# Graph attention and spectral diffusion over a 0/1 adjacency: four units of a row block share one transposed word, and two bits per edge are stored

### What is the reference?

```python
in_fts = inlayer2 @ W1.T
logits = adj * ((in_fts @ w2 + b2)[:, None] + (in_fts @ w3 + b3)[None, :])
coefs = softmax(leaky_relu(logits, 0.01) - 1e9 * (1 - (adj > 0)), axis=1)
x = layernorm(x + coefs @ x)                              # layer 0
x_spec = adj.T @ (x * mass[:, None])                      # layer 1
x = layernorm(x + adj @ (exp_of_eigenvalues * x_spec))
```

### What does the change do?

A label is now two bits, and unit k of a row block owns bits 2k and 2k+1 of the byte. ScalarE scales unit k to 3 << 2k; VectorE compares two units at once into 1 or 2, merges the four units' comparison bytes and the four units' edge bytes (three operations each), and one AND gives the labels of the whole row block. There is one group of four transposes and one copy from PSUM for a row block, and the masks are cut out by a shift and an AND. The edge bytes of a row block, 256 KB, go to DRAM. Stage 2's operands are now cut by VectorE from the bits in SBUF (the two halves of the word are read in turn, and joined in its fourth group), in another order of the groups; stage 3 is as before. A row's sums leave PSUM through four ScalarE operations with the row factors as scale, and ScalarE does the last normalising step. At the start the x loads stand ahead of the adjacency loads, which wait for the f rows' transfers.

```diff
-            def edge_bytes(ib, k, fresh=False):
...
-                act.activation(a8[:, at, :], stage[:, at, :], ACT.Copy, scale=float(EDGE_BITS)).then_inc(a8_ready, 1)
+            def edge_bytes(r, k):
...
+                act.activation(a[:, SLOT[k], :], stage[:, k, :], ACT.Copy, scale=float(3 << 2 * k)
+                               ).then_inc(a_ready, 1)
+            def bank_out(r, par, fresh=False):
+                act.wait_ge(transposed, r + 1)
...
+                act.activation(lt[:, par, :], tp_u16[par], ACT.Copy).then_inc(lt_ready, 1)
+            def sums_out(ib, par, first=False):
+                one = bass.ds(ib, 1)
+                act.wait_ge(multiplied, U * ib + U)
...
+                for k, (m, f, h) in enumerate(((0, row_pos, 0), (1, row_neg, 0), (0, row_pos, 1), (1, row_neg, 1))):
+                    last = act.activation(parts[:, k, :], acc(par, m)[:, h * ZL:(h + 1) * ZL], ACT.Copy,
+                                          scale=f[:, h, one])
+                last.then_inc(evicted, 1)
+            def row_block(ib, par, last, first, reuse):      # ScalarE
+                sums_out(ib - 1, 1 - par, first)
+                for k in (0, 2):
+                    if last < 1:
+                        edge_bytes(ib + 2, k)
+                if last < 2:
+                    bank_out(ib + 1, 1 - par)
+                if last < 1:
+                    edge_bytes(ib + 2, 1)
+                deviation(ib - 1)
+                if last < 1:
+                    edge_bytes(ib + 2, 3)
+                normalised(ib - 1, 1 - par, reuse)
...
+            def compare(r, j, fresh=False):
...
+                dve.tensor_scalar(c, f2row[:, 2 * j * UW:2 * (j + 1) * UW], nf1[:, bass.ds(r, 1)], 1.0,
+                                  ALU.is_gt, ALU.add).then_inc(c_step, 1)
+            def merge_c(r, j, fresh=False):
...
+                dve.scalar_tensor_tensor(dst, c_w[:, 1, :], 2, c_w[:, 0, :], ALU.logical_shift_left, ALU.bitwise_or
+                                         ).then_inc(c_step, 1)
+            def merge_all_c(r):
...
+                dve.scalar_tensor_tensor(t_w, c_w[:, 0, :], 4, t_w, ALU.logical_shift_left, ALU.bitwise_or
+                                         ).then_inc(c_step, 1)
+            def merge_a(r, j):
...
+                dve.tensor_tensor(a_w[:, 2 * j, :], a_w[:, 2 * j, :], a_w[:, 1, :], ALU.bitwise_or
+                                  ).then_inc(a_merged, 1)
+            def merge_all_a(r):
...
+                dve.tensor_tensor(a_w[:, 1, :], a_w[:, 0, :], a_w[:, 2, :], ALU.bitwise_or).then_inc(a_merged, 1)
+            def label(r, fresh=False):
...
+                dve.tensor_tensor(l_w, t_w, a_w[:, 1, :], ALU.bitwise_and).then_inc(l_ready, 1)
+            def bit_to_sign(dst, src, bit):
+                if bit <= 6:
+                    return dve.tensor_scalar(dst, src, 6 - bit, BIT, ALU.logical_shift_left, ALU.bitwise_and)
+                return dve.tensor_scalar(dst, src, bit - 6, BIT, ALU.logical_shift_right, ALU.bitwise_and)
+            def masks(r, k, par, fresh=False):
...
+                bit_to_sign(m_w[:, 0, k % 2, :], lt_w[:, par, :], 2 * k + 1)
+                bit_to_sign(m_w[:, 1, k % 2, :], lt_w[:, par, :], 2 * k).then_inc(masks_ready, 1)
+            def finish(ib, par, step):
...
+                    dve.wait_ge(evicted, ib + 1)
+                    dve.tensor_tensor(parts[:, 0:2, :], parts[:, 0:2, :], parts[:, 2:4, :], ALU.add).then_inc(fin, 1)
+                elif step == 1:
+                    dve.tensor_tensor(u, u, parts[:, 1, :], ALU.add).then_inc(fin, 1)
...
+            def row_block(ib, par, last, first=False):       # VectorE; last is 0 in the loop
+                masks(ib, 1, par)
+                merge_a(ib + 1, 1); merge_c(ib + 1, 1); merge_all_a(ib + 1)
+                fin_of(0)
+                merge_all_c(ib + 1)
+                fin_of(1)
+                masks(ib, 2, par)
+                fin_of(2)
+                label(ib + 1)
+                fin_of(3, 4, 5)
+                masks(ib, 3, par)
+                fin_of(6)
+                compare(ib + 2, 0)
+                fin_of(7)
+                merge_c(ib + 2, 0)
+                fin_of(8)
+                merge_a(ib + 2, 0)
+                masks(ib + 1, 0, 1 - par)
+                compare(ib + 2, 1)
+                fin_of(9, 10)
+            def piece(n, k):
...
+                bit_to_sign(piece_w[:, k % RING], src, 2 * (n % (G // 2)) + 1).then_inc(piece_ready, 1)
+            def join_halves(k):
...
+                dve.tensor_scalar(dst, dst, EVEN_BITS, None, ALU.bitwise_and).then_inc(halves_step, 1)
...
+                dve.scalar_tensor_tensor(dst, other_w[k % 2], ODD_BITS, dst, ALU.bitwise_and, ALU.bitwise_or
+                                         ).then_inc(halves_step, 1)
...
             def row_block(ib, par, last, reuse):             # TensorE
                 for k in range(U):
-                    if not (last and k + 2 >= U):
-                        transposes(ib, k + 2)
+                    if k == 2 and not last:
+                        transposes(ib + 1, 1 - par)
                     products(ib, k, par, False, reuse)
```

More of the change, by code:

```diff
@@ L35, in build @@
     SLOPE = 0.01
[L36 to L40, removed]
+    BIT, BIT_F8 = 0x40404040, 2.0
+    EVEN_BITS, ODD_BITS = 0x55555555, 0xAAAAAAAA
+    CONV = (0, 2, 1, 3)
+    SLOT = (0, 1, 2, 1)
     G = NB
@@ L211, in load_adj @@
                 sp.dma_start(stage[:, k, :], adj_t[ib, :, k * UW:(k + 1) * UW]).then_inc(adj_loaded[k], 16)
[L213 to L216, removed]
+            for k in range(XP):
                 load_x(k)
-            for k in range(2, U):
+            sp.wait_ge(fT_loaded, 32)
+            for k in CONV:
                 load_adj(0, k)
@@ L224, in store_x1, with row_block @@
             def store_x1(ib, par):
-                sp.wait_ge(fin, FIN * ib + FIN)
+                sp.wait_ge(x1_ready, ib + 1)
                 passed(sp, "sp")
                 sp.dma_start(x1_d[ib], x1[:, par, :]).then_inc(x1_stored[par], 16)
-            def row_block(ib, par, last, early):
+            def row_block(r, par, last, early):
                 for k in range(U):
-                    sp.wait_ge(a8_ready, U * ib + k + 1)
+                    sp.wait_ge(a_ready, U * r + k + 1)
                     passed(sp, "sp")
                     if not last:
[L234 to L241, removed]
+                        load_adj(r + 1, CONV[k])
+                sp.wait_ge(a_merged, AM * r + AM)
+                passed(sp, "sp")
+                sp.dma_start(aq_d[r], a[:, 1, :]).then_inc(aq_stored, 16)
+                if not early:
+                    store_x1(r - 3, 1 - par)
+                    load_xt(r - 1, 1 - par)
             for par in range(2):
@@ L252, in _ @@
             row_block(T - 2, 0, False, False)
-            row_block(T - 1, 1, True, False)
+            for k in range(U):
+                sp.wait_ge(a_ready, U * (T - 1) + k + 1)
+            for k in range(RING):
+                sp.wait_ge(aq_stored, 16 * (k + 1) * PI)
+                sp.dma_start(early_b[:, k * PI:(k + 1) * PI, :], aq_half[0, :, k * PI:(k + 1) * PI, :]
+                             ).then_inc(early_loaded[k], 16)
+            sp.wait_ge(a_merged, AM * T)
+            sp.dma_start(aq_d[T - 1], a[:, 1, :]).then_inc(aq_stored, 16)
@@ L268, in _ @@
[L268 to L281, removed]
+            sp.wait_ge(multiplied, UN)
@@ new lines, in _, with load_bits, load_other @@
+            sp.wait_ge(aq_stored, 16 * T)
+            def load_bits(k):
+                sp.dma_start(bits_b[:, k * PI:(k + 1) * PI, :], aq_half[0, :, k * PI:(k + 1) * PI, :]
+                             ).then_inc(bits_loaded[k], 16)
+            def load_other(k):
+                sp.dma_start(other_b[k % 2], aq_half[1, :, k * PI:(k + 1) * PI, :]).then_inc(other_loaded[k % 2], 16)
+            for k in range(RING, NPC):
+                load_bits(k)
+            for k in range(RING):
+                load_bits(k)
@@ L283, in _ @@
+            for par in range(2):
+                store_x1(T - 2 + par, par)
+            sp.wait_ge(masks_ready, UN)
+            for k in range(2):
+                load_other(k)
+            for k in range(2, NPC):
+                sp.wait_ge(halves_step, 2 * (k - 1))
+                load_other(k)
             for h in range(2):
@@ L297, in _ @@
             sp.wait_ge(fin, FIN * T)
+            sp.wait_ge(x1_ready, T)
             for k in range(2):
@@ new lines, in edge_bytes_first @@
+            def edge_bytes_first(k):
+                act.wait_ge(adj_loaded[k], 16)
+                if k == 3:
+                    act.wait_ge(a_merged, 1)
+                act.activation(a[:, SLOT[k], :], stage[:, k, :], ACT.Copy, scale=float(3 << 2 * k)
+                               ).then_inc(a_ready, 1)
+            def bank_out(r, par, fresh=False):
+                act.wait_ge(transposed, r + 1)
+                if not fresh:
```

(288 more changed lines are left out.)

259 lines of the change are left out of this document (113 added, 146 removed).

### What does the profiler show before the change?

The page is one execution under the profiler, slowest core; times in us unless marked ns, Lnnn a source line. Parts: engine busy times, 40 slices in busy tenths (PEclk is TensorE's granted clock), DMA queues, the critical chain, the costliest instruction groups (busy, mean ns, idle before and its releaser), DMA issues.

```text
span 2058.2 us, 49018 instructions
## 1 busy us (share of the span) xinstructions
PE 2009.7 (98%) x17872; PEld 1780.0 (86%) x17872; DVE 1375.6 (67%) x3150; ACT 975.7 (47%) x910; POOL 93.9 (5%) x205
## 2 busy tenths in 40 slices
PE   7599999999999999999999999999999999999999
PEld 3488888888888888888888888888888899999998
DVE  5988777787777877778776366556664444445453
ACT  0577777777777777777774000000002333333332
POOL 0000100001000010000101000000000000000000
PEclk8799999999999999999999999999999999999999
DMA  9399999999999999999996545444540000000000
GB/s 337 123 321 336 332 335 337 332 334 338 330 339 334 327 338 332 340 330 336 335 332 234 155 144 157 151 145 146 161 145 26 19 18 18 18 18 18 18 17 17
DMA packets 163789, 433.39 MB, mean 211 GB/s; under 512 B 11888, under 2 KB 110384, under 8 KB 130960
## 3 DMA queue, kind: packets, MB, share of 16 engines
q1 hardware_dynamic: 163440, 432.19, 62.3%
q0 software_dynamic: 144, 0.20, 0.1%
q10 hardware_dynamic: 144, 0.10, 0.0%
HBM read 356.85 MB, written 75.50 MB: 210 GB/s over the span
## 4 chain that ended last, share of the span: by engine, by line
PE 96%; DVE 3%; DMA 1%; issue 0%; ACT 0%; SPq 0%; ACTq 0%; DVEq 0%
PE bank L867 44%; PE bank L925 22%; PE bank L941 22%; PE bank L852 5%; PE bank L826 1%; PE bank L901 1%; DVE z_region L537 1%; DVE misc L531 1%; DMA misc<-f_region 0%; DVE misc L545 0%; DMA z_region<-in_in2T 0%; DVE misc L554 0%; PE bank L838 0%; DVE f_region L744 0%; DVE misc L713 0%
## 5 line engine op out<-in xcount | busy, mean ns | idle before, releaser
L867 PE MATMUL bank<-z_region,misc 128*128 128x258 f16 x8192 | 962.0, 274 | 0.0
L867 PEld LDWEIGHTS bank<-z_region,misc 128*128 128x128 fp8e4 x8192 | 802.9, 98 | 113.6
L371 ACT ACTIVATE misc<-stage_region 128x2048 uint8<-128x2048 f32 x256 | 487.6, 1905 | 37.0 <-DMA adj<-misc 33.5
L941 PE MATMUL bank<-stage_region,f_region 128*128 128x256 f16 x4096 | 458.9, 273 | 0.0
L925 PE MATMUL bank<-y_region,f_region 128*128 128x256 f16 x4096 | 447.6, 273 | 2.3 <-DVE misc L713 2.3
L925 PEld LDWEIGHTS bank<-y_region,f_region 128*128 128x128 fp8e4 x4096 | 400.7, 98 | 48.9 <-issue 2.5
L941 PEld LDWEIGHTS bank<-stage_region,f_region 128*128 128x128 fp8e4 x4096 | 401.7, 98 | 46.5
L378 ACT ACTIVATE misc<-bank 128x1024 uint16<-128x1024 uint16 x256 | 261.9, 1024 | 245.0 <-PE bank L852 244.8
L545 DVE TENSOR_SCALAR misc<-f_region,nf 128x2048 uint8<-128x2048 f32 x256 | 326.7, 1276 | 0.0
L562 DVE TENSOR_SCALAR misc<-misc 128x512 uint32<-128x512 uint32 x256 | 110.0, 430 | 196.6 <-PE bank L867 194.6
L852 PE MATMUL bank<-identf,misc 128*128 128x128 f32 x1024 | 154.3, 273 | 23.0 <-DVE misc L554 23.0
(11 more groups left out here) (93 smaller groups left out, 855.9 us busy)
## 6 DMA issues: line engine op xcount, KB each, us to landing
stage_region<-in_adj SPq DMA_DIRECT2D x256, 1024.0 KB, 8.4
adj<-misc SPq DMA_DIRECT2D x128, 512.0 KB, 9.4
f_region<-adj SPq DMA_DIRECT2D x64, 1024.0 KB, 5.4
z_region<-in_in2T SPq DMA_DIRECT2D x8, 1024.0 KB, 14.6
y_region<-in_x SPq DMA_DIRECT2D x4, 1024.0 KB, 18.2
xt<-in_x SPq DMA_DIRECT2D x64, 64.0 KB, 7.3
x_d<-x SPq DMA_DIRECT2D x64, 64.0 KB, 7.6
xt<-x_d SPq DMA_DIRECT2D x64, 64.0 KB, 1.7
```

Source lines behind the costliest of these rows:

```text
L371: act.activation(a8[:, at, :], stage[:, at, :], ACT.Copy, scale=float(EDGE_BITS)).then_inc(a8_ready, 1)
L867: last = pe.matmul(acc(par, m), m_8[:, m, k % 2, i // HL, :, i % HL], z[:, t, m, :], start=(t == 0), stop=(t == T - 1))
L941: last = pe.matmul(bank[4 + s][:, 0:2 * C], slab[:, r, t // HL, :, t % HL], z2[:, t, :], start=(t == 0), stop=(t == T - 1))
```

### How long did it take before?

| | |
|---|---|
| median time of the runs | 2059.98 us |
| the profiled execution: time / span | 2059.97 us / 2058.2 us |
| TensorE matmul busy, granted clock | 2009.7 us (98%), 0.989 |
| VectorE / ScalarE / GpSimd busy | 1375.6 / 975.7 / 93.9 us |
| DMA from 500 to 1000 us | 98% busy, 334 GB/s |
| DMA from 1160 to 1620 us (stage 2) | 42% busy, 129 GB/s |
| VectorE busy from 1160 to 1620 us | 270.1 of 460 us |
| chain that ended last | PE 96%, DVE 3%, DMA 1% |

### What was predicted before the run?

TensorE was taken to bound the stage 1 row blocks and stage 2, VectorE the start. 2060 - 82 (transposes) + 7 (start) + 3 (seams) = 1988 us, range 1974 to 2012.

### Faster or slower?

New time over old: 0.968, so faster.

The changed kernel takes 1993.79 us (median of four runs, 1993.18 to 1995.41) against 2059.43 us for the kernel before (four runs): a ratio of 0.968, interval 0.9665 to 0.9699, so 65.6 us less. The forecast said 1988 us, 1974 to 2012.

| stretch of TensorE's work | before | after | difference |
|---|---|---|---|
| up to the first products of row 1 | 110.8 us | 123.5 us | +12.7 |
| rows 1 to 63 | 1010.9 us | 930.2 us | -80.7 |
| gap before stage 2 | 0 us | 1.7 us | +1.7 |
| stages 2 and 3 | 936.5 us | 938.2 us | +1.7 |

What follows compares the result with a forecast made beforehand.

Steps and rivals of the forecast that it cites:

- three of four transpose groups gone from TensorE: Stage 1 row blocks: TensorE sets the pace, each falls from 16.04 to 14.75 us, 64 give back 82 us.
- VectorE stays under TensorE's pace: Stage 1 row blocks: VectorE needs an estimated 14.3 us, under TensorE's 14.75, perhaps with a few tenths lost in a block.
- the seven merges: VectorE in a stage 1 row block: seven merges in place of four labels, 4.4 us by starts.
- the finishing steps with their latencies: VectorE in a stage 1 row block: finishing 2.2 us, and some 0.5 us for chained results.
- Transfers do not stop the change: Stage 1 row blocks: 4.6 MB in 14.75 us is 311 GB/s, below the 334 GB/s moved before.
- The start: Before row 1's products: VectorE is the limit; wide compares and some 4 us more of merges lose 7 us.
- The seams: At the seams of the kernel: an allowance of 3 us added to the time.

### Why was the prediction right, and where it was off?

**The main cause: three of four transpose groups gone from TensorE.** The forecast said that TensorE sets the pace of stage 1, that four transposes cost 0.43 us, and that a row block would go from 16.04 to 14.75 us, 82 us in all. Measured: 16.07 us a row block before and 14.76 us after, and 80.7 us less over rows 1 to 63. With twelve transposes of other data put back into each row block, and everything else left as changed, the row block took 16.06 us again and the kernel 2080.3 us (one run). So neither the smaller store nor ScalarE's lighter evictions give the time without them.

**VectorE stays under TensorE's pace: right, by a small margin.** The forecast counted 14.3 us a row block against 14.75. The trace has VectorE waiting 18.5 us in 500 for the products, 0.54 us a row block, which leaves 14.2 us. That the total comes out within 0.1 us is in part luck. In the row block that starts at 603.88 us the seven merges take 4.7 us between starts and not 4.4, as some run beside GpSimd, which the forecast had no term for; the finishing steps with their latencies take 2.1 us, and 2.7 were allowed. The margin exists only because ScalarE takes the sums out of PSUM: with that work given back to VectorE the row block took 14.99 us and the kernel 2006.2 us, 12.4 us more. The four reads with their chained results take 1.51 us between starts; at 0.26 us each, as an overlap of 0.08 us would give, they would take 1.04.

**Transfers do not stop the change: right.** The forecast reckoned 311 GB/s, and 311 is what the trace shows. It compared them with the 334 GB/s of before as with a limit. With 1 MB a row block stored again the engines moved 359 GB/s, 97% busy, and the kernel took 2001.2 us, 7.4 us more. A limit near 334 would have cost that kernel all of the gain, with 16.1 us a row block. The Trainium skill, "DMA: Bandwidth & Descriptors", section "Specifications", puts the memory's bandwidth for one core at about 358 GB/s. The 359 GB/s of this run are close to it, but they are also about what a row block asks for (some 5.4 MB in 14.9 us), and in single stretches of 5 us the same run moved up to 427 GB/s. So over such stretches the figure was no ceiling for this core, and no run here shows where the ceiling is.

**The start: the mis-sized term.** The forecast allowed 7 us for the start, for wide compares and more merges on VectorE in front of row 1. Measured: row 1's products begin at 123.5 us where they began at 110.8, 12.7 us later. What was left out is the coupling of the two engines. VectorE waits for ScalarE three times, 8.6 us in all: once for a table half that stands behind a PSUM copy, and twice for edge conversions of row 1 that stand behind table halves which VectorE has not fed yet. A row block's labels need all four of its units, so one late conversion holds the whole block. With only ScalarE's order altered, row 1 begins at 114.3 us and the kernel takes 1985.8 us, 8.0 us less. The 3.5 us that remain against the kernel before are less than the forecast's 7 because another thing left out hides part of it: VectorE's work on the tables begins earlier. Its first read of the projected features from PSUM stands at 45.5 us with ScalarE's order altered, at 45.9 us in the changed kernel and at 48.3 us in the kernel before. Counted from there to row 1, the three take 68.8, 77.6 and 62.5 us. So VectorE's added work costs 6.3 us, close to the 7 of the forecast, the waits for ScalarE cost about 9 us, and the earlier begin gives 2.4 us back. Whether the new order of the loads moved the begin was not isolated by a run.

**The seams: right in size.** 3 us were allowed; the gap before stage 2 is 1.7 us, and stages 2 and 3 together are 1.7 us longer. The sum of the terms is -80.7 + 12.7 + 3.4 = -64.6 us, the difference of the two spans. What it is worth that stage 2 takes its operands from bits in SBUF in place of bytes from memory stays open: the two stages together differ by 1.7 us, and no run took it alone.

### What carries over to other kernels?

When one engine is busy without a gap, count what leaves its own queue, by the distance of starts, and then count the runner-up by starts as well: here 14.75 us of TensorE lay 0.5 us above VectorE, and one group of four PSUM reads decided which of them set the pace. A prologue in which two engines feed each other needs its own count of waits in program order, since an in-order engine that does the wrong piece first stalls the other; moving a few calls there gave 8 us. And a high busy share of the DMA engines is no proof of a ceiling; a run that asks for more bytes tests it.

### What did the runs show of the hardware?

**The DMA engines' busy share was nearly full below the rate they could reach.** They were 98% busy at 334 GB/s in the kernel before and 97% busy at 359 GB/s with the store made 1 MB; there, single stretches of 5 us reached 427 GB/s.

**VectorE and GpSimd slow each other.** In the changed kernel GpSimd's three operations of a row start just as VectorE merges. The timeline of the changed kernel, first without GpSimd, then beside it:

```profile
607.97 0.66 DVE L625 TENSOR_TENSOR misc<-misc 128x512 uint32<-128x512 uint32 x1
...
612.70 0.58 POOL L342 TENSOR_TENSOR ym<-x,mass 128x128 f32<-128x128 f32 x1 [12.55 <-ACT x L426]
...
612.94 0.89 DVE L625 TENSOR_TENSOR misc<-misc 128x512 uint32<-128x512 uint32 x1
...
613.45 0.53 POOL L345 CAST y_region<-ym 128x128 f32 x1 [0.17 <-POOL ym L342]
613.75 0.77 DVE L615 SCALAR_TENSOR_TENSOR misc<-misc 128x512 uint32<-128x512 uint32 x1
...
614.16 0.65 POOL L347 TENSOR_TENSOR y_region<-ym,y_region 128x128 f32 x1 [0.18 <-POOL y_region L345]
614.45 0.91 DVE L630 TENSOR_TENSOR misc<-misc 128x512 uint32<-128x512 uint32 x1
```

The same merge takes 0.66 us alone and 0.89 us beside GpSimd, and GpSimd's copy takes a mean of 532 ns where it took 293 before, when it ran beside other work of VectorE. By the mean durations this costs VectorE some 0.5 us a row block (L630 841 ns where L637, the same size, takes 675; L625 and L615 721 and 751), as much as it waits for TensorE. The Trainium skill, "SBUF — State Buffer", section "SBUF: two separate sides", says that the two share a pair of ports as an exclusive lock, taken by a VectorE operation with two SBUF inputs against a GpSimd operation that reads SBUF. That these merges, with two SBUF inputs, suffer agrees. By the lock a merge would wait for what is left of the GpSimd operation that it meets: 0.34, 0.23 and 0.36 us in these rows. The three merges take 0.23, 0.10 and 0.23 us longer than alone (0.66, 0.67 and, for the last one's size, 0.68 us), some 0.12 us less each. The trace shows the order of the delay and not whether the lock is held to the end. All this is read from the trace and was not isolated by a run.
